# Building self attention's first head group in two halves of the tokens, and dealing the next group's norm out over ten heads

## The chip, the cores and the metric

One core of a Trainium2 chip runs the whole kernel. The metric is the device time of one execution in microseconds (us), the median of several runs. The profile is one execution, recorded by the hardware profiler.

## What is computed

A decoder layer over 2048 tokens of width 256 (8 sequences of 256). It is a state-space block, a cross attention with 16 heads, and a feed-forward part that itself holds a self attention and four experts. The change lies in the self attention:

```
x = x + _attention(_rmsnorm(x, g1), wq, wk, wv, wo)
x = x + _moe(_rmsnorm(x, g2), gate, w1, w2, w3)
...
q = (x @ wq).reshape(B, S, N_HEADS, HEAD_DIM)      # 16 heads of 16
k = (x @ wk).reshape(B, S, N_KV_HEADS, HEAD_DIM)   # 4 key heads, each serves 4 query heads
v = (x @ wv).reshape(B, S, N_KV_HEADS, HEAD_DIM)
q = q * cos + _rotate_half(q) * sin
k = k * cos + _rotate_half(k) * sin
scores = q @ k / sqrt(HEAD_DIM), causal, softmax, @ v, then @ wo
```

The stage that follows self attention is the state-space block of the next four tiles of tokens. It begins with a layer norm of x, and that norm is computed ahead, inside self attention.

## The kernel before, in words

The 2048 tokens are worked in four groups of 512 (GT = 4 tiles of 128 tokens, two sequences). Each group passes the stages state-space block, cross attention (`stage_cross`) and self attention (`stage_attention`), one after the other. The experts run once, at the end, over all tokens. Each stage writes a program for every engine by hand. An engine runs its program strictly in order, and counting semaphores tie the engines together. Within a stage nothing but those waits sets the order.

`stage_attention` for one group goes like this.

1. TensorE projects q, k and v of four token tiles into the PSUM banks `ps[0..3]` (L100 to L102).
2. VectorE rotates q and k of each tile: two products for the sine part, one for the cosine part, a copy of v, and the sum into `rot` (L1407 to L1416).
3. ScalarE rounds q and k of the tile (L1309, L1310). GpSimd then computes what the rounding left out (L1160, L1161). q first, k second, on both engines.
4. When all four tiles are done, TensorE transposes k (L1238), and ScalarE copies it to `kT` (L1330).
5. `build(0)` transposes q of the first key head's four query heads (L1195). `build(1)` and `build(2)` repeat the high and the low part of its k over the partitions (L1191, 512 columns each).
6. ScalarE takes these out of PSUM in `built`: two copies with a mask per head (L1321), one unmasked copy `qb` (L1322, it lies in `rot`), then the two parts of `kv` (L1326). GpSimd masks the other two heads from `qb` (L1169).
7. Scores of head pass 0 wait for all of it.

A head pass `n` is one head of one sequence, so there are NHD = 32 of them, in four head groups (`m`) of PER = 8: four heads of the first sequence, then the same four heads of the second. In turn `n` of the loop TensorE does `scores(n+2)` (L1211), `turn(n)`, the transposes of the probabilities (L1221), in some turns a `build` for the next head group, and `values(n-1)` (L1233). VectorE does `masked(n)` (L1425), in even turns `place(n-1)` (L1433), in odd turns `normalise` (L1441, L1442). ScalarE does the two exponentials (L1336, L1339), in odd turns a copy of the transposed probabilities (L1347) and in some of them a `built`.

The norm of the next group's x (`normed`: statistics L128 and L129, an inverse root of three Newton steps L134 to L147, scaling L157) stands on VectorE between the last rotation and `masked(0)`. Its result is first read by TensorE in turn 22 (L1274).

Of the kernel before, what the change touches and what calls it, by code (L numbers as in the profile page):

```python
# [6 lines left out]
F32 = mybir.dt.float32  # L7
I32 = mybir.dt.int32
FR = mybir.dt.float32r
# [4 lines left out]
P = 128  # L14
# [122 lines left out]

def inverse_root_of(dve, ch, out, tmp):
# [4 lines left out]
    ch.link(dve.tensor_scalar(out.bitcast(I32), out.bitcast(I32), -1.0, float(0x5F3759DF), ALU.mult, ALU.add))  # L143
    for _ in range(3):
        ch.link(dve.tensor_tensor(t, out, out, ALU.mult))
        ch.link(dve.tensor_tensor(t, t, hv, ALU.mult))
        ch.link(dve.scalar_tensor_tensor(out=out, in0=t, scalar=1.5, in1=out, op0=ALU.add, op1=ALU.mult))  # L147

# [918 lines left out]
def stage_attention(nc, ctx, g, I, W, K, XN, XG, RAW, rows_of, ps, s, weights_in, last):  # L1067

    weights, at_rows, at_out = rows_of
    with ExitStack() as own:  # L1070
# [44 lines left out]
        FIRST = 2  # L1115
        BANKS = (BB, OB[0], OB[1])

# [32 lines left out]
        @block.gpsimd  # L1150
        def _(pool):
            pool.memset(v[:, :, :, AD], 1.0).then_inc(s["ones_set"], 1)  # L1152
            pool.tensor_copy(repeat[:], identr.bitcast(F32).rearrange("p (a d) -> p a d", d=AD).unsqueeze(2)
                             .to_broadcast([P, 2 * AKV, 2 * REP, AD])).then_inc(s["repeat_set"], 1)
            for t in range(GT):

                pool.wait_ge(s["qk_high"], 2 * t + 2)
                q = rot[:, t % 2, 0:AH * AD].rearrange("p (g d) -> p g d", g=AKV)
                k = rot[:, t % 2, AH * AD:NR * AD].rearrange("p (g d) -> p g d", g=AKV)
                pool.tensor_tensor(qs[:, t, :, 1, :], q, qs[:, t, :, 0, :].bitcast(F32), ALU.subtract).then_inc(s["qk_low"], 1)  # L1160
                pool.tensor_tensor(ks[:, t, :, 1, :], k, ks[:, t, :, 0, :].bitcast(F32), ALU.subtract).then_inc(s["qk_low"], 1)  # L1161
            for m in range(AKV):
                pool.wait_ge(s["built_placed"], 3 * m + 1)
                if m >= 2:
                    pool.wait_ge(s["scores_ready"], PER * (m - 1))
                for r in range(REP):
                    if m == 0 and r < FIRST:
                        continue
                    pool.tensor_scalar(qv[:, m % 2, r, :], qb, rows(r), None,  # L1169
                                       ALU.mult).then_inc(s["q_masked"], 1)  # L1170

        @block.tensor
        def _(pe):
# [3 lines left out]
            for t in range(GT):  # L1177
# [3 lines left out]
                ins.then_inc(s["qkv_projected"], 1)  # L1181
            pe.wait_ge(s["qk_low"], 2 * GT)

            def build(i):

                m, what = i // 3, i % 3
                bank = BANKS[i] if i < 3 else BB
                if i >= 3:
                    pe.wait_ge(s["built_placed"], i)
                if what:  # L1190
                    pe.matmul(bank[:], repeat[:, 2 * m + what - 1].rearrange("p a d -> p (a d)"), kT[:], start=True,  # L1191
                              stop=True).then_inc(s["built_ready"], 1)
                    return
                for t in range(GT):
                    ins = pe.transpose(bank[:, t * P:(t + 1) * P].bitcast(FR), qs[:, t, m].rearrange("p a b -> p (a b)"), identr)  # L1195
                ins.then_inc(s["built_ready"], 1)

            def scores(n):
                m, b, r = where(n)
                if n % PER == 0:  # L1200
                    pe.wait_ge(s["built_placed"], 3 * m + 3)
                if n == 0:
                    pe.wait_ge(s["q_masked_by_scalar"], FIRST)
                if n % PER < REP and n >= FIRST:
                    pe.wait_ge(s["q_masked"], REP * m + r + 1 - FIRST)
                if n >= 3:
                    pe.wait_ge(s["scores_masked"], 2 * (n - 2))
# [28 lines left out]

            for t in range(GT):
                ins = pe.transpose(SB[2][:, t * P:(t + 1) * P].bitcast(FR), ks[:, t].rearrange("p g c d -> p (g c d)"), identr)  # L1238
            ins.then_inc(s["k_turned"], 1)
            def turn_half(hf, src, bank, done):  # L1240
# [8 lines left out]
            pe.wait_ge(s["repeat_set"], 1)  # L1249
            pe.wait_ge(s["k_copied"], 1)  # L1250
            for i in range(3):
                build(i)
            scores(0)
            scores(1)
            for n in range(NHD + 1):
# [5 lines left out]
                if n % PER in (0, 2, 4) and n // PER + 1 < AKV:  # L1261
                    build(3 * (n // PER + 1) + n % PER // 2)
                if n >= 1:
                    values(n - 1)

                if n in NEXT:
                    k = NEXT.index(n)
                    if k == 0:
                        pe.wait_ge(s["built_placed"], 3 * AKV)
# [31 lines left out]
        def _(act):  # L1301
            for k in range(KD):
                act.wait_ge(s["y_turned"], k + 1)
                part_high(act, uh[:, k, :], TB[k][:], K["g1"][:, k:k + 1]).then_inc(s["y_high"], 1)
            for t in range(GT):
                act.wait_ge(s["qk_rotated"], t + 1)
                q = rot[:, t % 2, 0:AH * AD].rearrange("p (g d) -> p g d", g=AKV)
                k = rot[:, t % 2, AH * AD:NR * AD].rearrange("p (g d) -> p g d", g=AKV)
                act.activation(qs[:, t, :, 0, :], q, ACT.Copy).then_inc(s["qk_high"], 1)  # L1309
                act.activation(ks[:, t, :, 0, :], k, ACT.Copy).then_inc(s["qk_high"], 1)  # L1310

            def built(i):
                m, what = i // 3, i % 3
                bank = BANKS[i] if i < 3 else BB
                act.wait_ge(s["built_ready"], i + 1)
                if what == 0:
                    if m:
                        act.wait_ge(s["q_masked"], REP * m - FIRST)
                    else:
                        for r in range(FIRST):  # L1320
                            act.activation(qv[:, 0, r, :], bank[:], ACT.Copy, scale=rows(r)).then_inc(s["q_masked_by_scalar"], 1)  # L1321
                    ins = act.activation(qb, bank[:], ACT.Copy)  # L1322
                else:
                    if m >= 2:
                        act.wait_ge(s["scores_ready"], PER * (m - 1))
                    ins = act.activation(kv[:, m % 2, what - 1, :], bank[:], ACT.Copy)  # L1326
                ins.then_inc(s["built_placed"], 1)

            act.wait_ge(s["k_turned"], 1)
            act.activation(kT[:], SB[2][:], ACT.Copy).then_inc(s["k_copied"], 1)  # L1330
            for i in range(3):
                built(i)
            for n in range(NHD + 1):
# [14 lines left out]
                if n % PER in (1, 3, 5) and n // PER + 1 < AKV:  # L1348
                    built(3 * (n // PER + 1) + n % PER // 2)
                if n - 2 in NEXT:  # L1350
# [25 lines left out]
        def _(dve):  # L1376
# [25 lines left out]
            for t in range(GT):  # L1402
                dve.wait_ge(s["qkv_projected"], t + 1)
                src, a, b = halves(ps[t][:, 0:NR * AD]), halves(ra[:, t % 2]), halves(rb[:, t % 2])
                if t >= 2:
# [3 lines left out]
                ch.then(dve.tensor_tensor(b[:, :, 0], src[:, :, 1], table(t, 1), ALU.mult))  # L1409
                ch.then(dve.tensor_tensor(b[:, :, 1], src[:, :, 0], table(t, 2), ALU.mult))  # L1410
                ch.then(dve.tensor_copy(v[:, t, :, 0:AD],
                                        ps[t][:, NR * AD:AQKV].rearrange("p (h d) -> p h d", d=AD)))
                ch.sync()
                if t >= 2:
                    dve.wait_ge(s["qk_low"], 2 * (t - 1))
                dve.tensor_tensor(rot[:, t % 2, :], ra[:, t % 2, :], rb[:, t % 2, :], ALU.add).then_inc(s["qk_rotated"], 1)  # L1416

            def masked(n):
# [89 lines left out]
def stage_experts(nc, ctx, I, K, W, RAW, normed_rows, out, at_stage, ps, s, stored):  # L1508

    with ExitStack() as own:  # L1510
# [201 lines left out]
        def _(dve):  # L1712
# [145 lines left out]
         "x_high chain residual_added")  # L1858
SEM_C = ("next_x_in residual_added stored h_low ones_set repeat_set qk_high qk_low built_placed scores_ready "
         "q_masked y_normed y_turned y_low qkv_projected built_ready q_masked_by_scalar scores_masked "  # L1860
         "probs_exp probs_placed_by_scalar probs_placed_by_vector probs_turned heads_normalised values_ready "
# [109 lines left out]
```

## Time and profile before

| | |
|---|---|
| median of 3 runs | 1479.81 us (1479.68 to 1483.67) |
| span of the profiled execution, first to last instruction | 1475.8 us |
| TensorE busy, matmuls | 1223.5 us |
| VectorE busy | 958.9 us |
| ScalarE busy | 677.2 us |
| GpSimd busy | 262.4 us |
| mean granted TensorE clock | 0.909 |

The profile of the profiled execution gives its span only; the median of the runs is 4.0 us above that span. A busy share is a mean over stages that differ: TensorE is nearly always busy in the head loop, and idle for most of the stretch between the projection and the first scores. PE is TensorE's matmuls, PEld its weight loads, DVE VectorE, ACT ScalarE, POOL GpSimd.

### The profile page before, as it was taken

How to read it: one execution, taken by the hardware profiler on the slowest of the kernel's cores; microseconds unless marked ns; L12 is line 12 of the kernel's file. 1: busy time of each engine (PE TensorE's matmuls, PEld its weight loads, DVE VectorE, ACT ScalarE, POOL GpSimd, SP SyncE). 2: the span in 40 equal slices, each digit the busy share in tenths (PEclk: the TensorE clock that was granted, in tenths of full speed). 3: DMA queues.
4: the chain of work that ended last, by engine and by line, in shares of the span. 5: the costliest groups of instructions: out<-in, count | busy, mean ns of one | idle time of the engine just before them, and what ended most of it. 6: DMA issues, size and time to landing. Idle time of an engine off the chain costs nothing. (4 is left out here: it accounts for less than half of the span.)

```text
span 1475.8 us, 24651 instructions
## 1 busy us (share of the span) xinstructions
PE 1223.5 (83%) x8122; PEld 1088.3 (74%) x8122; DVE 958.9 (65%) x2994; ACT 677.2 (46%) x1498; POOL 262.4 (18%) x267
## 2 busy tenths in 40 slices
PE   0888996978799697888987969799597159999997
PEld 0567996956699696667986957699596148888886
DVE  5665766676567656766766676577656975555553
ACT  4625644735266175625635745366274403333331
POOL 3100003310000150100003310000150612333332
PEclk9899997989899889899997988999798559999999
DMA  5005510010263001006510010263510001222221
GB/s 206 29 1 128 126 35 14 1 58 1 57 140 90 15 1 30 29 1 140 133 29 1 1 58 1 67 148 73 222 50 32 0 15 30 37 37 39 40 38 22
DMA packets 45258, 80.34 MB, mean 54 GB/s; under 512 B 8432, under 2 KB 18160, under 8 KB 44496
## 3 DMA queue, kind: packets, MB, share of 16 engines
q1 hardware_dynamic: 36976, 69.19, 17.4%
q0 software_dynamic: 6720, 9.18, 3.9%
q8 instruction: 70, 1.15, 0.3%
q10 hardware_dynamic: 1440, 0.39, 0.1%
q14 instruction: 52, 0.43, 0.1%
HBM read 28.01 MB, written 8.78 MB: 25 GB/s over the span
## 5 line engine op out<-in xcount | busy, mean ns | idle before, releaser
L945 ACT ACTIVATE b_pp<-b_pp,b_nm 128x256 f32<-128x256 f32 x256 | 116.0, 501 | 87.0 <-DVE b_nm L983 86.1
L824 PEld LDWEIGHTS bank<-b_va,b_pt 128*128 128x128 f32 x1024 | 127.7, 191 | 4.1
L824 PE MATMUL bank<-b_va,b_pt 128*128 128x65 f32 x1024 | 128.5, 269 | 0.0
L1233 PE MATMUL bank<-c_v,c_pt 128*128 128x68 f32 x768 | 101.5, 269 | 0.1
L1211 PE MATMUL bank<-c_kv,c_qv 128*128 128x128 f32 (+1 forms) x512 | 95.5, 316 | 7.4 <-ACT c_kv L1326 7.4
L1169 POOL TENSOR_SCALAR c_qv<-c_rot,const 128x512 fp32r<-128x512 f32 x56 | 87.2, 1575 | 77.9 <-ACT c_rot L1322 77.9
L1233 PEld LDWEIGHTS bank<-c_v,c_pt 128*128 128x128 f32 x768 | 98.3, 193 | 1.7 <-DVE c_pt L1433 0.7
L983 DVE CUSTOM_DVE_ANT_0 b_pp<-bank,mask 128x256 f32<-128x256 f32 x256 | 96.9, 417 | 0.0
L100 PE MATMUL bank<-e_up_low,e_xh 128*128 x210 | 89.7, 427 | 1.8 <-DVE e_xl L178 1.8
L1696 ACT ACTIVATE e_th<-bank 128x512 f32<-128x512 f32 x35 | 21.0, 601 | 146.4 <-PE bank L102 146.4
L1425 DVE CUSTOM_DVE_ANT_0 c_pp<-bank,const 128x128 f32<-128x128 f32 (+1 forms) x256 | 80.1, 350 | 9.5 <-PE bank L1211 9.5
L1152 POOL MEMSET c_v<- 128x16 f32 x4 | 0.5, 127 | 474.4 <-POOLq L667 474.4
L811 PE MATMUL bank<-const,b_pp 128*128 128x128 f32 x512 | 78.5, 276 | 7.6 <-ACT b_pp L945 7.5
L1592 POOL DMA_INDIRECT out<-e_ys,e_ids x35 | 55.5, 1586 | 164.5 <-DVE e_ys L1827 160.3
L102 PE MATMUL bank<-e_up_high,e_xh 128*128 x210 | 84.3, 401 | 0.0
L101 PE MATMUL bank<-e_up_high,e_xl 128*128 x210 | 83.6, 398 | 0.0
L797 PE MATMUL bank<-k_low_twice,b_qst 128*128 128x256 f32 x256 | 76.3, 322 | 7.7 <-DMA b_qst<-b_ql 7.7
L1810 DVE SCALAR_TENSOR_TENSOR e_th<-e_th,bank 128x512 f32<-128x512 f32 x70 | 38.8, 554 | 65.8 <-ACT e_th L1696 57.1
L1211 PEld LDWEIGHTS bank<-c_kv,c_qv 128*128 128x128 f32 x512 | 73.3, 209 | 10.2 <-ACT c_kv L1326 10.2
L178 DVE SCALAR_TENSOR_TENSOR b_ql<-bank,b_qst 64x512 fp32r<-64x512 f32 x64 | 44.1, 689 | 53.6 <-ACT b_qst L916 30.5
L546 DVE SCALAR_TENSOR_TENSOR a_cv<-bank,taps,a_cv 128x510 f32<-128x510 f32 (+2 forms) x72 | 53.3, 740 | 35.4 <-ACT a_cv L478 33.7
L1336 ACT ACTIVATE c_pp<-c_pp,c_nm 128x128 f32<-128x128 f32 x128 | 51.5, 402 | 49.8 <-DVE c_nm L1425 49.8
(372 smaller groups left out, 3591.2 us busy)
## 6 DMA issues: line engine op xcount, KB each, us to landing
b_kst<-b_kh SPq DMA_DIRECT2D x128, 128.0 KB, 2.3
k_low_twice<-b_kl SPq DMA_DIRECT2D x128, 128.0 KB, 2.4
b_qst<-b_ql SPq DMA_DIRECT2D x64, 128.0 KB, 2.3
raw_up<-in_w SPq DMA_DIRECT2D x4, 768.0 KB, 10.2
raw_down<-in_w SPq DMA_DIRECT2D x4, 768.0 KB, 12.1
XN<-in_x SPq DMA_DIRECT2D x5, 512.0 KB, 3.4
context<-in_ctxT SPq DMA_DIRECT2D x4, 512.0 KB, 5.7
mask<-in_mask SPq DMA_DIRECT2D x4, 512.0 KB, 6.6
```

What stands on the lines that cost most here:

```text
L100: pe.matmul(out, ah, bl, start=start, stop=False)
L101: pe.matmul(out, al, bh, start=False, stop=False)
L102: return pe.matmul(out, ah, bh, start=False, stop=stop)
L797: pe.matmul(out, qst[:, j % 2, hp, tokens(b, qt)], klst[j % 2][:, hp, b * S:(b + 1) * S], start=True, stop=False)
L811: ins = pe.transpose(T2[n % 2][:, kt * S + qt * P:kt * S + (qt + 1) * P], pp[:, n % 3, qt, kt * P:(kt + 1) * P], ident)
L824: ins = pe.matmul(O2[u % 2][:, at:at + VW], pt[:, n % 2, kt * S + qt * P:kt * S + (qt + 1) * P], va[:, b * QT + kt, 2 * j + hp, :], start= ...
L945: act.activation(pp[:, n % 3, qt, :], pp[:, n % 3, qt, :], ACT.Exp, bias=nm[:, n % 4, qt:qt + 1], scale=-1.0).then_inc(s["probs_exp"], 1)
L983: dve.tensor_tensor_reduce(out=pp[:, n % 3, qt, :], in0=S3[n % 3][:, qt * S:(qt + 1) * S], in1=mask[:, b * QT + qt, :], scale=-1.0, scalar ...
L1169: pool.tensor_scalar(qv[:, m % 2, r, :], qb, rows(r), None, ALU.mult).then_inc(s["q_masked"], 1)
L1211: ins = pe.matmul(SB[n % 3][:, qt * P:qt * P + w], qv[:, m % 2, r, at:at + P], kv[:, m % 2, part, b * S:b * S + w], start=part == 0, stop= ...
L1233: ins = pe.matmul(OB[u % 2][:, at:at + AKV * AVW], pt[:, n % 4, i * P:(i + 1) * P], v[:, b * QT + kt].rearrange("p a b -> p (a b)"), start ...
L1425: dve.tensor_tensor_reduce(out=pp[:, n % 4, w], in0=SB[n % 3][:, w], in1=causal[:, (QT - 1 - qt) * P:QT * P], scale=-AD ** -0.5, scalar=3e ...
```

## The change

It touches only `stage_attention` and the helper of the inverse root. The work is the same except that some operations are cut in two.

- The first key head's build is done per half `hf`, that is per two token tiles, which is one sequence. `turn_first(hf)` transposes k and q of two tiles, `repeat_first(hf)` makes both parts of the repeated k (256 columns each) in one bank, and `scores` of the first sequence wait for the first half alone.
- ScalarE's order is written out by hand: the splits of tiles 0, 1 and 2, then three copies for half 0, the split of tile 3, and the rest.
- ScalarE and GpSimd take k before q. VectorE copies v after the rotated sum, with a semaphore of its own.
- The unmasked q of half 0 goes to `early`, a piece of the buffer for the probabilities.
- The norm of the next group leaves the place before `masked(0)` and is dealt out: in passes n = 8 to 11 the statistics of one tile each, in 12 the seed of the root, in 13 to 15 one Newton step each, in 16 and 17 the scaling of two tiles each. Each piece stands right behind `masked(n)`.

The core of the diff:

```diff
+        KB, QB, VB = TB, (OB[0], BB), (OB[1], OB[1])
+        NORM = 8
+        early = pt[:, 3, 0:QT * P]
...
+            def turn_first(hf):
+                pe.wait_ge(s["qk_low"], 2 * QT * (hf + 1))
+                for t in range(QT):
+                    ins = pe.transpose(KB[hf][:, t * P:(t + 1) * P].bitcast(FR),
+                                       ks[:, hf * QT + t].rearrange("p g c d -> p (g c d)"), identr)
+                ins.then_inc(s["k_turned"], 1)
+                for t in range(QT):
+                    ins = pe.transpose(QB[hf][:, t * P:(t + 1) * P].bitcast(FR),
+                                       qs[:, hf * QT + t, 0].rearrange("p a b -> p (a b)"), identr)
+                ins.then_inc(s["first_q_built"], 1)
+            def repeat_first(hf):
+                pe.wait_ge(s["k_copied"], hf + 1)
+                if hf:
+                    pe.wait_ge(s["first_kv_placed"], hf)
+                for part in range(2):
+                    ins = pe.matmul(VB[hf][:, part * QT * P:(part + 1) * QT * P],
+                                    repeat[:, part].rearrange("p a d -> p (a d)"), kT[:, cols(hf)], start=True, stop=True)
+                ins.then_inc(s["first_kv_built"], 1)
...
-            for i in range(3):
-                build(i)
+            turn_first(0)
+            repeat_first(0)
+            pe.wait_ge(s["v_copied"], 1)
+            turn_first(1)
             scores(0)
+            repeat_first(1)
             scores(1)
...  (ScalarE)
+            split(0)
+            split(1)
+            split(2)
+            copy_k(0)
+            mask_first(0, 0)
+            place_first_kv(0)
+            split(3)
+            place_first_q(0)
+            mask_first(0, 1)
+            copy_k(1)
+            place_first_q(1)
+            place_first_kv(1)
+            mask_first(1, 0)
+            mask_first(1, 1)
...  (GpSimd)
+            for hf in range(2):
+                pool.wait_ge(s["first_q_placed"], hf + 1)
+                for r in range(FIRST, REP):
+                    pool.tensor_scalar(qv[:, 0, r, cols(hf)], first_q(hf), rows(r), None,
+                                       ALU.mult).then_inc(s["q_masked"], 1)
...  (VectorE)
-            dve.wait_ge(s["next_x_in"], 16)
-            normed(dve, ch, xr, XN, st, mvn, rstn, nt, s["next_normed"])
             for n in range(NHD + 3):
                 if n < NHD:
                     masked(n)
+                if NORM <= n < NORM + GT + 6:
+                    next_norm(n - NORM)
```

`first_q(hf)` is `early` for half 0 and the upper half of `qb` for half 1; `cols(hf)` are the 256 columns of the half. `copy_k`, `mask_first`, `place_first_q` and `place_first_kv` are one ScalarE copy each, of 256, 256, 256 and 2 x 256 columns.

## Rows read from the trace of the kernel before

**Rows 1.** The page's first part: busy us (share of span) and instructions.

```profile
PE 1223.5 (83%) x8122; PEld 1088.3 (74%) x8122; DVE 958.9 (65%) x2994; ACT 677.2 (46%) x1498; POOL 262.4 (18%) x267
```

**Rows 2.** One tile's instructions: count, duration ns min/median/max, first and last start, form.

```profile
L1330 ACT ACTIVATE c_kT<-bank x4: 597/597/597, 240.0 to 1065.4; 128x512 fp32r<-128x512 f32 x4
```

**Rows 3.** Timeline, first group, rotation to first transposes: start, us, engine, line, idle before.

```profile
233.34 0.62 DVE L1416 TENSOR_TENSOR c_rot<-c_ra,c_rb 128x320 f32<-128x320 f32 x1
...
234.03 0.34 PE L102 MATMUL bank<-aqkv_high,uh 128*128 128x384 f32 x1
...
235.31 0.56 POOL L1161 TENSOR_TENSOR c_ks<-c_rot,c_ks 128x64 fp32r<-128x64 f32 x1
...
236.49 0.21 DVE L1411 COPY c_v<-bank 128x64 f32<-128x64 f32 x1
236.73 0.71 DVE L1416 TENSOR_TENSOR c_rot<-c_ra,c_rb 128x320 f32<-128x320 f32 x1
...
237.37 0.41 DVE L128 BATCH_NORM_STATS2 c_st<-XN 128x6 f32<-128x256 f32 x1
237.48 0.42 ACT L1309 ACTIVATE c_parts<-c_rot 128x256 fp32r<-128x256 f32 x1 [1.18 <-DVE c_rot L1416]
237.80 0.24 ACT L1310 ACTIVATE c_ks<-c_rot 128x64 fp32r<-128x64 f32 x1
...
238.12 0.72 POOL L1160 TENSOR_TENSOR c_parts<-c_rot,c_parts 128x256 fp32r<-128x256 f32 x1 [0.49 <-ACT c_ks L1310]
...
239.17 0.75 PE L1238 MATMUL bank<-identr,c_ks 128*128 128x128 f32 x4 [4.81 <-POOL c_ks L1161]
```

**Rows 4.** The same timeline, from the copy of k to the first turn.

```profile
239.96 0.60 ACT L1330 ACTIVATE c_kT<-bank 128x512 fp32r<-128x512 f32 x1 [1.92 <-PE bank L1238]
...
241.22 1.18 PE L1191 MATMUL bank<-c_kT,c_repeat 128*128 128x512 f32 x2
...
241.46 1.27 ACT L1321 ACTIVATE c_qv<-bank,const 128x512 fp32r<-128x512 f32 x2 [0.90 <-PE bank L1195]
...
242.07 1.38 DVE L157 TENSOR_SCALAR c_xr<-XN,c_mvn,c_rstn 128x256 f32<-128x256 f32 x4
...
243.09 1.09 ACT L1326 ACTIVATE c_kv<-bank 128x512 fp32r<-128x512 f32 x2
...
244.24 2.93 PE L1211 MATMUL bank<-c_kv,c_qv 128*128 128x128 f32 x12 [1.84 <-ACT c_kv L1326]
245.50 0.29 DVE L1425 CUSTOM_DVE_ANT_0 c_pp<-bank,const 128x128 f32<-128x128 f32 x1 [2.05 <-PE bank L1211]
...
246.82 0.59 PEld L1221 LDWEIGHTS bank<-const,c_pp 128*128 128x128 f32 x3
```

**Rows 5.** Windows of 1 us, first group: length, PE busy (x), PEclk, DMA.

```profile
239.00:240.00 1.00, 0.75 (x4) 0.53 0.00 0
...
249.00:250.00 1.00, 1.00 (x10) 0.85 0.00 0
```

**Rows 6.** Timeline of PEld: the weight loads of `turn(3)` and `turn(16)`.

```profile
252.23 0.36 PEld L1221 LDWEIGHTS bank<-const,c_pp 128*128 128x128 f32 x3
...
272.27 0.35 PEld L1221 LDWEIGHTS bank<-const,c_pp 128*128 128x128 f32 x3
```

**Rows 7.** Timelines of DVE, ACT and PEld around turns 11 and 12.

```profile
264.53 0.18 DVE L1441 RECIPROCAL c_rc<-bank 128x4 f32<-128x4 f32 x1 [1.14 <-PE bank L1233]
...
265.44 0.55 DVE L1433 COPY c_pt<-bank 128x384 f32<-128x384 f32 x1
```

```profile
265.21 0.40 ACT L1336 ACTIVATE c_pp<-c_pp,c_nm 128x128 f32<-128x128 f32 x1 [0.41 <-DVE c_nm L1425]
```

```profile
266.63 0.87 PEld L1233 LDWEIGHTS bank<-c_v,c_pt 128*128 128x128 f32 x6
```

**Rows 8.** Groups of the first stage, shapes apart: count, busy us, mean ns, idle before.

```profile
L1169 POOL TENSOR_SCALAR c_qv<-c_rot,const 128x512 fp32r<-128x512 f32 x14 | 21.7, 1567 | 19.5 <-ACT c_rot L1322 19.5
...
L1339 ACT ACTIVATE c_pp<-c_pp,c_nm 128x256 f32<-128x256 f32 x32 | 16.3, 508 | 0.0
```

More of the change, by code:

```diff
@@ L1181, in _ @@
                 ins.then_inc(s["qkv_projected"], 1)
[L1182 removed]
+            def turn_first(hf):
[16 more added lines that the diff above has]
+                ins.then_inc(s["first_kv_built"], 1)
             def build(i):
[L1186 to L1188 removed]
+                m, what = i // 3 + 1, i % 3
+                if i:
                     pe.wait_ge(s["built_placed"], i)
+                else:
+                    pe.wait_ge(s["first_q_placed"], 2)
+                    pe.wait_ge(s["first_masked"], 2 * FIRST)
                 if what:
[L1191 removed]
+                    pe.matmul(BB[:], repeat[:, 2 * m + what - 1].rearrange("p a d -> p (a d)"), kT[:], start=True,
                               stop=True).then_inc(s["built_ready"], 1)
@@ L1199, in scores @@
                 m, b, r = where(n)
[L1200 to L1206, printed above, removed]
+                if m == 0:
+                    if r < FIRST:
+                        pe.wait_ge(s["first_masked"], FIRST * b + r + 1)
+                    else:
+                        pe.wait_ge(s["q_masked"], (REP - FIRST) * b + r + 1 - FIRST)
+                    if r == 0:
+                        pe.wait_ge(s["first_kv_placed"], b + 1)
+                else:
+                    if n % PER == 0:
+                        pe.wait_ge(s["built_placed"], 3 * m)
+                    if n % PER < REP:
+                        pe.wait_ge(s["q_masked"], REP * m + r + 1)
+                if n < 3:
+                    pe.wait_ge(s["v_copied"], n + 2)
+                else:
                     pe.wait_ge(s["scores_masked"], 2 * (n - 2))
@@ L1304, in _, with split @@
                 part_high(act, uh[:, k, :], TB[k][:], K["g1"][:, k:k + 1]).then_inc(s["y_high"], 1)
-            for t in range(GT):
+            def split(t):
                 act.wait_ge(s["qk_rotated"], t + 1)
@@ L1444, in normalise, with next_norm @@
                                   o.unsqueeze(3).to_broadcast([P, 2, QT, AD]), ALU.mult).then_inc(s["heads_normalised"], 1)
-            dve.wait_ge(s["next_x_in"], 16)
-            normed(dve, ch, xr, XN, st, mvn, rstn, nt, s["next_normed"])
+            def next_norm(step):
+                if step < GT:
+                    if step == 0:
+                        dve.wait_ge(s["next_x_in"], 16)
+                    moments(dve, ch, XN[:, step, :], st[:, step, :], mvn[:, step, :])
+                elif step == GT:
+                    ch.sync()
+                    ch.link(dve.tensor_scalar(nt[:, 1], mvn[:, :, 1], LN_EPS, None, ALU.add))
+                    root_seed(dve, ch, rstn[:], tmp)
+                elif step < GT + 4:
+                    root_step(dve, ch, rstn[:], tmp)
+                else:
+                    for t in range((step - GT - 4) * 2, (step - GT - 3) * 2):
+                        dve.tensor_scalar(xr[:, t, :], XN[:, t, :], mvn[:, t, 0:1], rstn[:, t:t + 1],
+                                          ALU.subtract, ALU.mult).then_inc(s["next_normed"], 1)
             for n in range(NHD + 3):
```

81 lines of the change are left out of this document (43 added, 38 removed).

## The prediction, made before the change was run

> **What bounds the kernel now.** The page's first part [rows 1] shows TensorE 83% busy. This says the head loops and the projections are TensorE's, and nothing about the stretch that the change edits, so I read that stretch by itself. One tile finds it: `kT` is written once per group, four times in all [rows 2], so whatever is won counts four times. The timeline of the first group then gives the chain. The last rotation runs 236.73 to 237.44, the two splits on ScalarE to 238.04, GpSimd's remainders to the transposes of k at 239.17 [rows 3]. The copy of k starts at 239.96, the masks at 241.46, the copies of `kv` at 243.09, the scores at 244.24, `masked(0)` at 245.50 and `turn(0)` at 246.82 [rows 4]. From the last rotation's end to `turn(0)` are 9.4 us, in which TensorE waits for one small thing after another: the idle figures are 4.81 us before the transposes of k [rows 3] and 1.84 before the scores [rows 4].
>
> Two more things are to be seen. First, the granted clock: its mean is 0.53 of full speed in the window 239 to 240, where TensorE starts again after the projection's last matmul at 234.37 [rows 3] (so it drops from 2.4 to 1.2 GHz about there), and it rises only at about 249.15, that is 4.9 us after the scores began (in the window 249 to 250 the mean is 0.85) [rows 5]. So the first head passes are done at half clock. Second, the norm: VectorE starts it at 237.37 [rows 3] and ends at 242.07 + 1.38 = 243.45 [rows 4]. That is 6.1 us, all inside a wait: VectorE is idle for another 2.05 us until the first scores [rows 4].
>
> In the loop TensorE is never idle. `turn(3)` loads at 252.23 and `turn(16)` at 272.27 [rows 6]: 20.04 us for 13 turns with four builds, 1.54 per turn. VectorE has slack there: it is idle 1.14 us before a `normalise`, every second turn [rows 7].
>
> **The first half's chain after the change, step by step.** I take the first group's times as a clock and add durations. Tile 1's rotated sum begins at 233.34 now [rows 3]. It no longer has the v copy (0.21) in front, so tile 1 and tile 3 are ready about 0.2 earlier: 233.75 and 237.2. VectorE's total is unchanged, the copy only moves behind.
>
> - Half 0's remainders are done on GpSimd at about 235.7 (they end at 235.31 + 0.56 = 235.87 now [rows 3]). TensorE transposes two k and two q tiles by 236.3. It was idle here, so this is free.
> - ScalarE splits tile 2 until about 236.1, copies half of k. A copy of 256 columns I take at 0.40: the bounds are 0.24 for 64 columns [rows 3] and 0.51 for an exponential of 256 [rows 8], the copies of 512 being 0.60 [rows 4]. Then the mask of head 0 to 236.9, and `kv` of half 0 (2 x 256 columns, 0.60) to 237.65, after two repeat matmuls on idle TensorE.
> - This last copy stands in front of the split of tile 3, which is ready at 237.2. So the split ends at 238.25 instead of 238.04. GpSimd's two operations follow (0.72 + 0.32 to 0.56) and the transposes of half 1 can start at about 239.35 instead of 239.17 [rows 3]. That costs 0.2.
> - TensorE transposes half 1, four tiles at half clock, 0.75 as the four now [rows 3], and starts `scores(0)` at 240.1. Its inputs are ready since 237.65. Now it starts at 244.24: 4.1 earlier.
> - ScalarE is what is late next. Two unmasked copies and half 1 of k fit before. But `kv` of half 1 waits for `repeat_first(1)`, which TensorE does only after `scores(0)`. One pass of scores at half clock is 0.86 us (12 matmuls and more in 2.93 [rows 4], three passes with the tail). Repeat runs 241.0 to 241.7 (two matmuls of 512 take 1.18 [rows 4], of 256 about half and a tail). `kv` is copied to 242.35, two masks to 243.1, and only then ScalarE takes `exp(0)`, which was ready since about 241.9. `exp(0)` ends at 244.0 and `turn(0)` starts at 244.0 instead of 246.82 [rows 4]: 2.8 earlier. Behind these masks are queued `exp(0)`, `exp(1)`, `place(0)` and the next group's q, and TensorE waits for the first of them, about 0.7 us after `scores(2)`.
> - GpSimd masks 256 columns four times instead of 512 twice. A mask of 512 is 1.57 [rows 8]; half of it, 0.8, is taken. The bounds are 0.72, the subtraction of 256 columns [rows 3], and the whole 1.57. From 239.4 the four end at 242.6, and `scores(2)`, at 242.2, needs only the first. At the upper bound that first mask ends at 241.0, still in time; the fourth, at 245.7, would hold `scores(7)`, near 249, not at all.
>
> **The clock.** TensorE will be in nearly unbroken work from 239.35 instead of 244.24. With the same 4.9 us between the start of unbroken work and the rise as now [rows 4, 5], the clock rises at about 244.25; I allow 0.3 either way. Then `turn(0)` to `turn(3)` run at full clock. Now they take 252.23 - 246.82 = 5.4 us [rows 4, 6]. At full clock three turns with two builds, the first without `values`, are 3 x 1.54 less about 0.4 = 4.2, and I add 0.3 for the last cold bit: 4.5. So `turn(3)` starts at about 248.5, 3.7 earlier. I take 3.4, because ScalarE has then a backlog of two exponentials (1.7 us), a copy (0.5) and the q of the next group (0.6), and has only 0.41 + 0.17 of slack in a pair of turns to work it off; the row that shows the 0.41 is in [rows 7].
>
> The Trainium skill (TensorE: Matmul & The Clock Gate, What's actually happening) says that half clock is the default and that activity releases it. The trace agrees: 0.53 when work comes back after the gap, 0.85 when it has gone on for 5 us [rows 5]. By that rule the small work that the change puts into the gap at 235.7 to 237 could keep the clock up; this is a rival below.
>
> **The norm in the loop.** Ten pieces. Now the norm takes 6.1 us in all, so about 0.55 for each tile's statistics, 0.7 for the seed, 0.6 for a Newton step, 0.8 for scaling two tiles (1.38 for four [rows 4], with waits). In odd turns a piece falls into VectorE's idle 1.14 before `normalise` [rows 7] (I take 0.9 where the turn before has no build and TensorE comes sooner): free. In even turns it delays `place(n-1)`. That one ends at 265.44 + 0.55 = 265.99 and its reader loads at 266.63 [rows 7]: 0.64 of slack, and I take 0.5 in turns without a build. So 8, 10 and 16 cost nothing, 12 (0.7) and 14 (0.6) cost some 0.1 each. The piece also delays `masked(n+1)`, hence an exponential of ScalarE, which has 0.6 idle per pair: 0.1 more. Sum 0.3 per group. The bounds: 0 when all fits, and 1.5 if each of the five even pieces costs 0.3. At turn 22, where the norm is first read, it is four turns old.
>
> **Sum.** 3.4 - 0.3 = 3.1 us a group, times four 12.4. The profiled execution's span would be 1475.8 - 12.4 = 1463.4, the time 1479.8 - 12.4 = 1467.4 (the 4.0 between span and median is taken as fixed). What follows each stage is released by this stage's end, and the experts' weights are loaded long before, so nothing should eat the shift.
>
> **Rivals.** What a measurement of this kernel can tell from no change is 0.3%, 4.4 us, or 1.1 a group.
>
> - *Smaller: ScalarE holds the start.* The order of its copies is a chain of single waits. If `kv` of half 1 and the masks come 0.5 later than summed, and the backlog above is paid in full in turns 1 to 5 (another 0.6), 3.1 becomes 2.0 a group: 1471.8. For it: ScalarE is the engine that all wait for at 241 to 244. Against: by the sum it has nothing to do between 239.1 and 239.9, so a late tile 3 is caught up. Chance 0.2.
> - *Larger: the clock stays up through the gap.* Then `scores(0)` to `turn(0)` also run at full clock. Three passes of scores shrink from 2.6 to 1.6, but `exp(0)` behind ScalarE's copies gains only the half of that. 4.1 a group: 1463.4. For it: TensorE is idle from 234.37 to 239.17 [rows 3], and that gap is now cut in two. Against: the work put in is only some 1.2 us in 5. Chance 0.14.
> - *No change.* Less than 1.1 a group: the half chain saves its 4.1 at the scores, but something else, say `turn(1)` behind the ScalarE backlog, lets the loop reach `turn(3)` at its old time. Chance 0.06.
> - *Slower: every norm piece lengthens the loop.* TensorE is never idle in the loop, so if VectorE's chain (scores, `masked`, exponential, turn) is as long as TensorE's turn, all 6.1 us of the norm land on it: 6.1 - 3.4 = 2.7 a group slower, 1490.6. It decides from 4.5 us per group on. Against: the 1.14 idle before each `normalise` [rows 7]. Chance 0.03; another 0.01 for something unseen.
>
> The forecast itself has 0.56, with its own range 1465 to 1470. The predicted time is 1467.4. Range: 1462 to 1474. It holds the forecast, the larger rival, and the smaller one with some margin, and leaves out no change and slower. Faster by over 0.3%: 0.89; within: 0.07; slower: 0.04.
>
> **What the changed profile would show.** `scores(0)` starting about 2.9 us after the last rotation's end, not 6.8. ScalarE's row before the first exponential without idle time, a TensorE wait of 0.5 to 0.8 us before the first turn. The clock's rise some 5 us earlier against the last rotation. From `turn(3)` on the same 20.0 us for 13 turns, plus 0.3 where the norm stands; VectorE's idle time before `normalise` smaller in turns 9 to 17. The prediction is wrong if the turns 8 to 17 are longer than 1.6 us each, or if ScalarE's idle time between 241 and 244 is not gone but moved behind `turn(0)`.

## The result, and the profile after

The changed kernel takes 1471.62 us (median of 10 runs, 1469.78 to 1477.23) against 1477.95 for the kernel before, run beside it (10 runs). The ratio is 0.9958, 95% interval [0.9941, 0.9975]: 0.42% faster, 6.3 us, where 12.4 were forecast. The profiled execution of the changed kernel took 1473.56 us, 1.9 above the median.

The page's first part of the changed kernel, columns as in [rows 1]:

```profile
span 1471.7 us, 24755 instructions
...
PE 1229.4 (84%) x8130; PEld 1093.3 (74%) x8130; DVE 963.5 (65%) x2994; ACT 676.2 (46%) x1514; POOL 261.9 (18%) x275
```

TensorE's busy time went up by 5.9 us with only eight more instructions. That is the first hint that it ran slower somewhere.

The timeline of the changed kernel, first group, answers to [rows 3] and [rows 4]:

```profile
235.41 0.32 POOL L1181 TENSOR_TENSOR c_ks<-c_rot,c_ks 128x64 fp32r<-128x64 f32 x1 [1.02 <-ACT c_parts L1364]
...
235.69 0.72 POOL L1182 TENSOR_TENSOR c_parts<-c_rot,c_parts 128x256 fp32r<-128x256 f32 x1
235.76 0.99 DVE L1489 TENSOR_TENSOR c_rot<-c_ra,c_rb 128x320 f32<-128x320 f32 x1
...
237.78 1.00 DVE L1489 TENSOR_TENSOR c_rot<-c_ra,c_rb 128x320 f32<-128x320 f32 x1
...
240.60 0.47 PE L1211 MATMUL bank<-identr,c_ks 128*128 128x128 f32 x2 [2.42 <-POOL c_parts L1182]
...
241.12 1.18 PE L1266 MATMUL bank<-c_kv,c_qv 128*128 128x128 f32 x4
...
244.82 0.50 PEld L1276 LDWEIGHTS bank<-const,c_pp 128*128 128x128 f32 x3 [0.69 <-ACT c_pp L1415]
```

From the start of the last rotated sum (L1489) to `turn(0)` (L1276) it is 7.04 us instead of 10.09 [rows 3, 4]: the start of the chain came as forecast. But the sum itself grew from 0.71 to 1.00.

The weight loads of `turn(0)` to `turn(3)` in the changed kernel's timeline, for [rows 6]:

```profile
246.82 0.59 PEld L1276 LDWEIGHTS bank<-const,c_pp 128*128 128x128 f32 x3
249.60 0.59 PEld L1276 LDWEIGHTS bank<-const,c_pp 128*128 128x128 f32 x3
251.59 0.35 PEld L1276 LDWEIGHTS bank<-const,c_pp 128*128 128x128 f32 x3
```

Together with the 244.82 above, three turns take 6.77 us; before, 5.41 [rows 4, 6]; forecast, 4.5. The duration of a load tells the clock: 0.59 at half, 0.35 at full. The changed kernel's windows of 1 us say the same, beside [rows 5]:

```profile
240.00:241.00 1.00, 0.40 (x4) 0.51 0.00 0
...
244.00:245.00 1.00, 0.61 (x3) 0.50 0.00 0
...
249.00:250.00 1.00, 1.00 (x6) 0.50 0.00 0
250.00:251.00 1.00, 1.00 (x9) 0.87 0.00 0
```

A mean of 0.87 in the window 250 to 251 puts the rise at about 250.3, 9.1 us after the first scores (241.1); before, the same reading of 0.85 gives 249.3, 5.1 after the scores. The clear view is from the start of the last rotated sum. In this group the clock falls 2.3 us behind it in both kernels (at 239.1 and 240.0) and rises 12.6 us behind it before, 12.5 after. Over the four groups the rise comes 12.3 to 13.5 us behind it before and 12.3 to 15.6 after, and the half clock lasts 10.2 us in all of them but the changed kernel's third. So it stayed where it was, and the change moved more of TensorE's work into it. The forecast had the rise at 244.25 on the clock of before, 7.5 us behind that start.

The third thing is in VectorE's timeline at pass 12, the seed of the norm:

```profile
264.93 0.63 DVE L1529 TENSOR_SCALAR c_nt<-c_mvn 128x4 f32<-128x4 f32 x1
265.59 0.17 DVE L141 TENSOR_SCALAR c_nt<-c_nt 128x4 f32<-128x4 f32 x1
265.67 0.16 DVE L142 TENSOR_SCALAR c_rstn<-c_nt 128x4 int32<-128x4 int32 x1
265.87 0.57 DVE L143 TENSOR_SCALAR c_rstn<-c_rstn 128x4 int32<-128x4 int32 x1
266.47 0.56 DVE L1508 COPY c_pt<-bank 128x384 f32<-128x384 f32 x1
```

Four operations on four columns take 1.51 us instead of 0.65. TensorE's side of it, the loads of `values(11)`:

```profile
267.08 0.74 PEld L1288 LDWEIGHTS bank<-c_v,c_pt 128*128 128x128 f32 x6 [0.88 <-DVE c_pt L1508]
```

And what GpSimd was doing at that time, four masks for the next head group from 261.77 to 267.96:

```profile
261.77 6.19 POOL L1193 TENSOR_SCALAR c_qv<-c_rot,const 128x512 fp32r<-128x512 f32 x4 [8.66 <-ACT c_rot L1388]
```

Read over all four groups, in us per group, as a mean of four (times from the weight loads of the turns):

| stretch | before | changed | difference | forecast |
|---|---|---|---|---|
| start of the last rotated sum to turn 0 | 10.00 | 7.04 | -2.96 | -2.8 |
| turn 0 to turn 3 | 5.59 | 7.06 | +1.47 | -0.9, taken as -0.6 |
| turn 3 to turn 16 | 20.03 | 21.07 | +1.04 | +0.3 |
| turn 16 to turn 31 | 23.30 | 23.30 | 0 | 0 |

These four stretches give back only 1.8 us in the whole profiled execution, and the two spans differ by 4.1. The rest lies outside them, above all between turn 31 of a group and the last rotated sum of the next. Of the edits only the order in the rotation of q and k falls there. The first of these gaps went from 216.7 to 214.9 us, and over the profiled executions of all kernels here a gap takes 214.5 to 217.3. So a profile of one execution can't settle a total to better than some 2 us, and the stretches above are what the edits are read by. Of the 6.3 us between the medians they explain less than a third.

The third group stands out. Its half clock lasts 13.65 us (786.16 to 799.81) where the other three have 10.2, and its turns 0 to 4 take 1.5 us more than theirs. That is most of the 1.9 us by which this execution lies above the median.

### The profile page after: what moved, and what is told of

The parts are those of the page before. It is cut to its first block and busy times, and to the rows that moved or that the text cites. A ratio compares the mean times of both kernels' runs of the same rounds, so it can differ in the third digit from the quotient of the medians.

```text
span 1471.7 us, 24755 instructions
## 1 busy us (share of the span) xinstructions
PE 1229.4 (84%) x8130; PEld 1093.3 (74%) x8130; DVE 963.5 (65%) x2994; ACT 676.2 (46%) x1514; POOL 261.9 (18%) x275
## 5 line engine op out<-in xcount | busy, mean ns | idle before, releaser
L1288 PE MATMUL bank<-c_v,c_pt 128*128 128x68 f32 x768 | 105.0, 274 | 2.0 <-DVE c_pt L1508 1.9
L1266 PE MATMUL bank<-c_kv,c_qv 128*128 128x128 f32 (+1 forms) x512 | 98.7, 321 | 0.0
L1193 POOL TENSOR_SCALAR c_qv<-c_rot,const 128x512 fp32r<-128x512 f32 x48 | 74.2, 1563 | 76.2 <-ACT c_rot L1388 76.2
L189 DVE SCALAR_TENSOR_TENSOR b_ql<-bank,b_qst 64x512 fp32r<-64x512 f32 x64 | 44.1, 689 | 52.4 <-ACT b_qst L927 30.8
```

Of the source, the lines that this page charges most:

```text
L1193: pool.tensor_scalar(qv[:, m % 2, r, :], qb, rows(r), None, ALU.mult).then_inc(s["q_masked"], 1)
L1266: ins = pe.matmul(SB[n % 3][:, qt * P:qt * P + w], qv[:, m % 2, r, at:at + P], kv[:, m % 2, part, b * S:b * S + w], start=part == 0, stop= ...
L1288: ins = pe.matmul(OB[u % 2][:, at:at + AKV * AVW], pt[:, n % 4, i * P:(i + 1) * P], v[:, b * QT + kt].rearrange("p a b -> p (a b)"), start ...
```

## The experiments

Each was run beside the kernel before; ratios are against that.

**The norm back in its old place, the build in halves.**

```diff
-                if NORM <= n < NORM + GT + 6:
-                    next_norm(n - NORM)
...
+            normed(dve, ch, xr, XN, st, mvn, rstn, nt, s["next_normed"])
             for n in range(NHD + 3):
```

> The changed kernel with one part undone: the next group's norm stands whole before masked(0) again. Theory A (the norm had to leave for the half-wise build to pay): VectorE starts it at about 238.9 on the changed kernel's clock and needs 6.1 us or more, so masked(0) begins at about 245.3 instead of 242.34 and turn(0) about 2.2 us later than in the changed kernel, 9.3 us after the last rotated sum begins instead of 7.04; turn 12 to turn 13 falls from 2.4 back to 1.69 and turn 3 to turn 16 from 20.9 to 20.0. Per group 2.2 lost and 0.95 won, in all 3 to 6 us slower than the changed kernel, near the kernel before. Rival B (exp(0) was held by ScalarE and the clock anyway, the norm's place matters little): turn(0) stays within 0.5 us of 7.04 and the kernel gets 3 to 4 us faster than the changed one, because the loop has no norm in it.

1498.69 us, ratio 1.0142 [1.0125, 1.0159]: far slower than any theory had. Turn 0 comes at 9.40, 2.4 us later than in the changed kernel, as theory A says, and turn 12 to 13 is 1.69 again. But in the second, third and fourth group the clock stays at half until turn 7, and turns of 2.77 and 3.20 us follow turn 0 up to there. The windows of the second group:

```profile
520.00:523.00 3.00, 1.63 (x10) 0.50 0.04 8
523.00:526.00 3.00, 3.00 (x15) 0.50 0.00 0
...
538.00:541.00 3.00, 3.00 (x15) 0.50 0.00 0
541.00:544.00 3.00, 3.00 (x28) 0.94 0.00 0
```

TensorE is busy all the time from 523 on and gets half the clock until about 541. In the kernel before, the scores of passes 0 to 2 are followed without a pause by the rest, and the clock comes after 5 us; here a pause of 2.75 us lies behind them, and the head turns leave the clock down for 18 us more. But the pause alone doesn't decide it. The first group has the same work and the same pause, and there the clock is back about 3 us after turn 0 (at 247.9):

```profile
246.00:248.00 2.00, 0.10 (x1) 0.50 0.00 0
248.00:251.00 3.00, 3.00 (x16) 0.50 0.00 0
251.00:254.00 3.00, 3.00 (x26) 0.96 0.00 0
```

The half clock lasts 10.2 us in that group and 27.3 in each of the others. This moved the question from ScalarE to the clock.

**The norm dealt out, the build as before.**

```diff
-            normed(dve, ch, xr, XN, st, mvn, rstn, nt, s["next_normed"])
...
+                if NORM <= n < NORM + GT + 6:
+                    next_norm(n - NORM)
```

> The kernel before with one part of the change alone: the norm dealt out over passes 8 to 17, the build as before. Theory A (the seed's piece stalls the loop): turn 12 to turn 13 takes 2.4 us instead of 1.69, turn 3 to turn 16 about 20.9 instead of 20.04, and nothing is won at the start, because masked(0) waits for the scores and not for the norm: 0.9 x 4 = 3.6 us slower than before. Rival B (the stall in turn 12 comes from the changed start, for instance a ScalarE backlog, not from the norm): turn 12 to turn 13 is 1.7 to 1.8 and the time is within 1 us of before.

1481.15 us, ratio 1.0018 [1.0002, 1.0033], 2.7 us slower. Turn 12 to 13 takes 2.39 in three groups and 2.52 in the first. Turn 3 to turn 16 takes 20.9 to 21.2. Theory A: the stall belongs to the norm alone.

**The norm's seed clear of GpSimd's masks.** Three of the four statistics and one Newton step still run beside masks.

```diff
-        NORM = 8
+        NORM = (2, 3, 4, 5, 7, 8, 9, 11, 15, 16)
...
-                if NORM <= n < NORM + GT + 6:
-                    next_norm(n - NORM)
+                if n in NORM:
+                    next_norm(NORM.index(n))
```

> The changed kernel with the ten norm pieces at passes 2, 3, 4, 5 (statistics), 7 (seed), 8, 9, 11 (Newton steps), 15, 16 (scaling), so that the seed runs while GpSimd masks nothing. Theory A (two of the seed's four small operations are held up by GpSimd's mask of q): the two take 0.17 us instead of 0.49 to 0.63 and 0.57, the seed's piece 0.65 instead of 1.51, no turn from 8 on is longer than 1.85, turn 3 to turn 16 is 20.0 to 20.2 instead of 20.9, and the kernel is 3 us (2 to 4) faster than the changed one. Rival B (the piece is long because of its chain of waits, wherever it stands): the operations stay at 0.5 and the stall moves to turn 7.

1468.61 us, ratio 0.9940 [0.9923, 0.9957], about 2.7 us better than the changed kernel by the ratios. The seed's two operations, all four groups, by line:

```profile
L1529 DVE TENSOR_SCALAR c_nt<-c_mvn x4: 161/161/166, 256.8 to 1076.0; 128x4 f32<-128x4 f32 x4
...
L143 DVE TENSOR_SCALAR c_rstn<-c_rstn x4: 170/170/170, 257.2 to 1076.5; 128x4 int32<-128x4 int32 x4
```

In the changed kernel the same lines read:

```profile
L1529 DVE TENSOR_SCALAR c_nt<-c_mvn x4: 491/494/629, 264.9 to 1087.4; 128x4 f32<-128x4 f32 x4
...
L143 DVE TENSOR_SCALAR c_rstn<-c_rstn x4: 569/571/572, 265.9 to 1088.2; 128x4 int32<-128x4 int32 x4
```

Turn 3 to turn 16 is 20.02 to 20.03 and turn 16 to 31 stays 23.29: from turn 3 on the norm is free, with three of its pieces in even passes (4, 8 and 16).

**The seed in another even pass.** This tells place from company: pass 14 is even like 12, but GpSimd is idle in it.

```diff
-        NORM = 8
+        NORM = (8, 9, 10, 11, 14, 15, 16, 17, 18, 19)
```

> The changed kernel with the seed and all that follows two passes later: statistics at 8 to 11 as before, seed at 14, Newton steps at 15 to 17, scaling at 18 and 19. Pass 14 is an even pass like 12, but GpSimd masks nothing in it; in passes 18 and 19 it does. Theory A (GpSimd's running mask holds the seed's two operations, not their place): they take 0.16 to 0.17 us instead of 0.49 and 0.57, the seed's piece 0.65, turn 14 to turn 15 at most 0.3 longer than 1.46, turn 12 to turn 13 back at 1.69. If scaling is held by the same masks, its operations take longer than 0.41 in passes 18 and 19; if not, turn 3 to turn 22 is 0.6 to 0.9 us shorter than in the changed kernel (30.5 to 30.8). 2 to 3.5 us faster than the changed kernel. Rival B (an even pass can't take a seed, whoever is running): the stall of 0.7 us moves to turn 14.

Its line for the seed's last operation is back at the short time:

```profile
L143 DVE TENSOR_SCALAR c_rstn<-c_rstn x4: 170/170/172, 267.8 to 1093.6; 128x4 int32<-128x4 int32 x4
```

Turn 12 to 13 is 1.69, turn 14 to 15 1.66 (0.2 longer than 1.46, about what a slack of 0.5 leaves of 0.65). So it was GpSimd, not the even pass. And scaling, moved into the masks of passes 18 and 19, is now held itself: in every group one of its four operations takes 0.74 us (normally 0.40), the first pair 1.06, and turn 18 to 19 takes 2.02 instead of 1.69:

```profile
273.83 1.06 DVE L1535 TENSOR_SCALAR c_xr<-XN,c_mvn,c_rstn 128x256 f32<-128x256 f32 x2
```

That gives back much of what the seed won; the kernel takes 1470.28, ratio 0.9955 [0.9943, 0.9967], the same as the changed kernel. The expectation of 2 to 3.5 us was too high: turn 3 to turn 22 is 30.2 to 30.3 in three groups, only 0.3 to 0.5 less than in the changed kernel (30.5 to 30.8), or 1 to 2 us in all. The profiled run, at 1474.62 us, also shows how one late clock moves a total: in its third group turns 2 to 5 still take 3.20, 2.77 and 3.20, and turn 16 comes 3.5 us later than in the other groups.

**GpSimd's subtractions in the old order.**

```diff
-                pool.tensor_tensor(ks[:, t, :, 1, :], k, ...)
                 pool.tensor_tensor(qs[:, t, :, 1, :], q, ...)
+                pool.tensor_tensor(ks[:, t, :, 1, :], k, ...)
```

> The changed kernel with GpSimd's two subtractions of a tile in the old order, q first. Theory A (the rotated sum on VectorE waits for the end of GpSimd's subtraction that is running): GpSimd's 0.72 us operation begins 0.3 earlier, the sums of tiles 2 and 3 take about 0.7 instead of 1.0, the half 1 transposes come 0.3 to 0.6 us earlier after the projection, in all 1 to 2.5 us faster than the changed kernel. Rival B (the sums are long for another reason, such as the v copy behind them): they stay at 1.0.

```profile
233.66 0.72 POOL L1181 TENSOR_TENSOR c_parts<-c_rot,c_parts 128x256 fp32r<-128x256 f32 x1 [1.02 <-ACT c_parts L1364]
234.01 0.72 DVE L1489 TENSOR_TENSOR c_rot<-c_ra,c_rb 128x320 f32<-128x320 f32 x1
```

GpSimd's operation ends at 234.38, the sum at 234.73: 0.35 later. In the changed kernel they end at 236.41 and 236.75, 0.34 apart. So the sum waits for GpSimd's running subtraction to end and then takes 0.35. Theory A. The period of a tile falls from 2.02 to 1.75 us, which is what it was before the change. The time is 1469.88, ratio 0.9951 [0.9934, 0.9968], which is not distinct from the changed kernel's 0.9958.

**One matmul in TensorE's pause before turn 0.**

```diff
+                if n == 0:
+                    pe.matmul(TB[1][:], uh[:, 0, 0:P], uh[:, 0, :], start=True, stop=True)   # added work, read by nobody
                 if n < NHD:
                     turn(n)
```

> The changed kernel with one more matmul of 512 columns (its result is read by nobody) between scores(2) and turn(0), where TensorE sits idle for 0.39 us. Theory A (that pause is why the clock stays at half until turn 3): TensorE's work is unbroken from the second half's transposes on, the clock rises some 3 us earlier, turn(0) to turn(3) takes 5 to 5.5 us instead of 6.8, and the kernel is 4 to 7 us faster than the changed one. Rival B (the pause is not what keeps the clock down): the rise stays 12.3 to 12.6 us behind the start of the last rotated sum, turn(0) to turn(3) stays at 6.7 to 6.8, and the time is the changed kernel's or 1 us more.

```profile
244.00:245.00 1.00, 1.00 (x6) 0.50 0.00 0
245.00:246.00 1.00, 1.00 (x8) 0.50 0.00 0
246.00:247.00 1.00, 1.00 (x10) 0.98 0.00 0
```

The window before turn 0 is full now, and the clock rises at 246.0, 9.0 us behind the start of the last rotated sum in place of 12.5, and the half clock lasts 6.8 us in all four groups in place of 10.2 or more. Turn 0 to 3 takes 5.10 to 5.19 us. 1467.39, ratio 0.9925 [0.9899, 0.9951]: 4 to 5 us won by adding work. Theory A, with one reserve: the run closes the pause and adds work at once, so it doesn't tell which of the two counts.

**The clock kept up through the whole gap.**

```diff
+            busy(5)
             turn_first(0)
+            busy(2)
             repeat_first(0)
+            busy(10)
             pe.wait_ge(s["v_copied"], 1)
             turn_first(1)
```

`busy(n)` is n of the matmul above.

> The changed kernel with matmuls of 512 columns whose result nobody reads in TensorE's idle stretches between the projection and the second half's transposes: 5 before the first half's transposes, 2 before its repeats, 10 behind them. At full clock one is 0.21 us. Theory A (the half clock at the start of the loop is what is missing of the forecast): the clock does not fall, three passes of scores take 1.6 instead of 2.6 us, turn(0) comes 0.5 to 0.8 us earlier and turn(0) to turn(3) takes 4.2 to 4.6 us instead of 6.8; 3 us a group, 10 to 13 us faster than the changed kernel. Rival B (turns 0 to 3 are held by ScalarE's backlog): turn(0) to turn(3) stays above 5.5 even at full clock, 3 to 6 us faster. Rival C (the clock falls anyway): no gain, or the extra matmuls at half clock delay the second half's transposes.

```profile
239.00:240.00 1.00, 0.85 (x6) 1.00 0.00 0
...
246.00:247.00 1.00, 1.00 (x11) 1.00 0.08 16
```

The clock doesn't fall between the projection and the loop in any group. Turn 0 comes at 6.26, turn 0 to 3 takes 4.25 or 4.26 us in every group; the forecast's 4.2 for full clock was right, and there is no trace of a ScalarE backlog. 1458.46 us, ratio 0.9861 [0.9835, 0.9887].

**Which of the gaps loses it: only the last.**

```diff
             repeat_first(0)
+            busy(10)
             pe.wait_ge(s["v_copied"], 1)
```

> The changed kernel with the 10 extra matmuls behind the first half's repeats alone, none in the earlier stretch of 1.6 us. Theory A (it is the last, longest idle stretch of 2.4 us in which the clock is lost): the clock stays up and the time is that of the kernel with all 17, 1458 to 1460. Rival B (the earlier stretch is enough to lose it): the clock falls near 240 as before, the extra matmuls then cost or win little, 1466 to 1473.

```profile
236.00:237.00 1.00, 0.39 (x4) 1.00 0.00 0
...
239.00:240.00 1.00, 0.89 (x7) 1.00 0.00 0
```

1459.1 us, ratio 0.9871 [0.9851, 0.9891], no different from all 17. Theory A: the first stretch, with TensorE 0.36 and 0.39 busy, costs no clock (its pauses are 1.27 and 0.61 us); the 2.4 us before the second half's transposes do.

**The kernel before, kept warm.** Extra matmuls of the same kind (21 before the transposes of k, 2 before those of q, 7 before the scores) in the kernel before.

```diff
+            busy(21)
             pe.wait_ge(s["qk_low"], 2 * GT)
...
+            busy(2)
             pe.wait_ge(s["k_copied"], 1)
             for i in range(3):
                 build(i)
+            busy(7)
```

> The kernel before (build in one piece, norm whole) with extra matmuls of 512 columns whose result nobody reads: 21 between the projection and the transposes of k, 2 before the transposes of q, 7 before the scores. It measures what the half-wise build is worth when the clock is equal. Theory A (the half-wise build wins its 3 us at the first turn at any clock): turn(0) comes at about 9.3 us behind the start of the last rotated sum, turn 3 at about 13.7, and the kernel stands 8 to 12 us above the changed kernel with extra matmuls (1458.5), that is 1466 to 1470. Rival B (the change's own gain is mostly an effect of the clock): 1460 to 1463.

```profile
245.71 0.31 PEld L1219 LDWEIGHTS bank<-const,c_pp 128*128 128x128 f32 x3 [0.56 <-ACT c_pp L1346]
```

1469.68 us, ratio 0.9945 [0.9928, 0.9961]. Turn 0 at 9.07, turn 3 at 13.33. Against the warm changed kernel (6.26 and 10.52) the half-wise build wins 2.8 us a group at equal clock, 11.2 in all. The dealt norm takes 1.0 a group back between turns 3 and 16 (21.0 against 20.0), so by the stretches the whole change is worth 7.3 us. The spans of the two profiled executions differ by 8.0 and the medians by 11.2, and what lies outside the stretches isn't explained.

**Both repairs, without extra work.**

```diff
-        NORM = 8
+        NORM = (2, 3, 4, 5, 7, 8, 9, 11, 15, 16)
...
-                pool.tensor_tensor(ks[:, t, :, 1, :], k, ...)
                 pool.tensor_tensor(qs[:, t, :, 1, :], q, ...)
+                pool.tensor_tensor(ks[:, t, :, 1, :], k, ...)
```

> The two schedule repairs together, without extra work: the norm's pieces clear of GpSimd's masks (2, 3, 4, 5, 7, 8, 9, 11, 15, 16) and GpSimd's q before k. Theory A (they are independent, one in the loop, one before it): the gains add, 3 us from the norm and 1 to 2 us from the sums, 1466 to 1467.5 beside the changed kernel's 1471.6. Rival B (the clock's rise is tied to the projection, so an earlier start only lengthens the half-clock part): only the norm's 3 us remain, 1468.5.

1468.84, ratio 0.9931 [0.9904, 0.9957]: no better than the norm's repair alone. Rival B: the sums take 0.3 less a tile, but the clock rises about 15 us behind the projection's last matmul with and without that, so turn 0 to 3 grows from 6.8 to 6.9.

**The next head group's transposes ahead of turn 0.** Real work for the pause, on top of both repairs.

```diff
+                if n == 0:
+                    build(0)
                 if n < NHD:
                     turn(n)
```

> Both repairs, and build(0), the next head group's q transposes, in front of turn(0) instead of behind it: real work fills TensorE's pause before turn(0), nothing is added. Theory A (any work in the pause serves): the clock rises some 3 us earlier as with the one extra matmul, turn 3 comes 12.2 to 12.6 us behind the start of the last rotated sum instead of 14.0, 1462 to 1465. Rival B (four transposes are too little, or they end before the pause): the rise stays where it is and the time is 1468 to 1470.

```profile
243.00:245.00 2.00, 2.00 (x11) 0.50 0.00 0
245.00:247.00 2.00, 2.00 (x19) 0.98 0.00 0
```

1460.07 us, ratio 0.9881 [0.9859, 0.9902], below what was expected. Turn 3 comes at 10.8 to 12.2 instead of 14.0. In the second group the clock came back at 514.7, 3.4 us after it fell. This version adds nothing to the kernel's work.

**Both repairs, kept warm** (5, 2 and 9 extra matmuls).

> Both repairs and the extra matmuls (5, 2 and 9). Theory A: the gains of the repairs and of the clock add to about 15 to 17 us against the changed kernel, 1455 to 1457, with turn 3 at about 10.9 us behind the start of the last rotated sum instead of 13.8 and turn 3 to turn 16 in 20.0. Rival B (the repairs' gain is inside what the clock gives back): 1459 to 1461.

1454.16 us, ratio 0.9837 [0.9811, 0.9863], the fastest here: 1.6% below the kernel before. Turn 0 at 6.28, turn 3 at 10.54, turn 16 at 30.56. Against the warm kernel without repairs 4.3 us by the medians, of which turns 3 to 16 give 3.9 (20.02 instead of 21.0 a group). So at full clock too it is the norm's repair that counts; GpSimd's order brings next to nothing.

## Why the prediction was right or wrong, step by step

The direction was right, and the time lies inside the range, 4.2 us above the forecast. The account behind it was wrong in its largest term, the clock, and about half of the forecast gain came. That the time fell inside the range is partly luck: the profiled stretches explain 1.8 us of the gain against 12.4 forecast, and the kernel before, run beside it, was 1.9 us faster (1477.95) than the 1479.8 from which the forecast started. The 4.0 us between span and median, which the forecast took as fixed, compared two different executions; within one execution of these runs the time lies 1.8 to 1.9 above the span.

*Half 0 early, half 1 0.2 later.* The first part held. The second was mis-sized: the rotated sums did not come 0.2 earlier, since the new order on GpSimd puts its 0.72 us operation on top of VectorE's sum. The last sum ends 0.4 us later against the projection's last matmul (234.98 to 238.78, before 234.03 to 237.44). The prediction had the row with a sum of 0.71 in its hands [rows 3] and read it as the sum's own cost; it ended 0.35 behind GpSimd's.

*Scores at 240.1, turn 0 2.8 earlier, ScalarE the late one.* Right: scores started 3.3 us behind the last sum's start (before 7.5), turn 0 2.96 earlier, with TensorE waiting 0.39 us on ScalarE's exponential.

*The clock rises 4.9 us after work resumes, turn 0 to turn 3 takes 4.5.* This is the step that failed, and the largest: +1.47 us a group where -0.6 was taken. The prediction expected the rise "some 5 us earlier against the last rotation"; it came 12.5 us behind the start of the last rotated sum, before 12.6. The 4.9 (rightly read 5.1) were carried over from a start without a pause to one with a pause. The forecast itself named the pause ("about 0.7 us after `scores(2)`") and called the work "nearly unbroken"; one matmul in that pause brings the rise 3.5 us earlier. At full clock the 4.2 are 4.26.

*ScalarE's backlog, 0.3 deducted for it.* Not there. At full clock the turns run as the sum without it says.

*The norm, 0.3 a group.* Right in kind, wrong in size: 1.04 in the mean (0.9 in the second and fourth groups; the first has longer turns 7 and 12, the third a rest of half clock). The seed was put at 0.7 and took 1.51, so it overran the slack of 0.64 and TensorE stood 0.88. The other nine pieces cost 0.2 together. The duration was taken from a stretch in which GpSimd did not mask. The prediction's own sign of being wrong, turns 8 to 17 over 1.6 us each, came: they take 1.67 in the mean (before 1.58), most of the difference in turn 12.

*The rivals.* The measured time is that of the rival "smaller" (1471.8), but not by its mechanism, which the warm kernel rules out. "The clock stays up" did not happen by itself; where it was made to happen, it was worth more than the 1 us a group that the rival gave it: 3.3 by the medians, because the comparison is with a start that had more of its work in the half clock than the forecast assumed. That the norm lengthens the loop by all of itself was far off.

The net, from the runs: at equal, full clock the change is worth 11.2 us by the medians and 7.3 by the stretches. At the chip's own clock it is 6.3 by the medians and 1.8 by the stretches. Keeping warm is worth 8.4 us to the kernel before and 13.2 to the changed one, so some 5 us of the change's gain (4.8 by the medians, 5.3 by the stretches) went into work that is now done at half clock.

What stays open: what about TensorE's work raises the clock. Busy share doesn't tell, since 18 us of full windows left it at half in three groups of the kernel with the norm whole, and some 3 us behind the same pause were enough in its first group. Why groups of one kernel with the same work get it at different times is open too, and so is the part of the gain outside the stretches.

## What to carry to other kernels

A chain that is shortened on an engine with a clock gate has to be priced at both clocks; look for the pauses that the new order leaves behind its first burst, and put work that is due anyway into them. A piece of work on VectorE that is moved can change its duration with what GpSimd does at the new place: check that before its old duration is used. An operation that looks long in the trace may be short and waiting; its end against the neighbour's end shows it.

## What the runs showed of the hardware that was not expected

VectorE's operations can be held while GpSimd works. A rotated sum with two SBUF inputs (128x320) ends 0.34 to 0.35 us behind the end of GpSimd's subtraction and takes 0.49 alone. A tensor_scalar on 128x4 takes 0.17 alone and 0.49 to 0.63 beside GpSimd's masks, in all four groups; scaling of 128x256 took 0.74 instead of 0.40 in one of four operations of each group. The Trainium skill (GPSIMD Engine Reference, Specifications) says that the two share SBUF interfaces and that VectorE's instructions with two SBUF inputs, or in a two-port mode, contend. The trace agrees for the sum. It goes less far for the rest: of the seed's four operations two were held and two (L141 and L142, 0.17 and 0.16) were not, and the Newton step's products with two SBUF inputs took 0.156 beside the same masks. No run here shows in which mode the tensor_scalars ran.

The granted clock stayed at 0.50 for 18 us in which TensorE was busy all the time, at turns of 2.77 and 3.20 us instead of 1.46 and 1.69. The Trainium skill (TensorE: Matmul & The Clock Gate, What's actually happening) says that activity releases the throttle; the starts without a pause agree with it, and this stretch shows that being busy is not the whole of it.
